# One expert stage of a two-layer model: products of split operands replaced by whole fp32 products, with longer rings

**Profiler page.** The page is one execution under the profiler, slowest core; times in us unless marked ns, Lnnn a source line. Parts: engine busy times, 40 slices in busy tenths (PEclk is TensorE's granted clock), DMA queues, the critical chain, the costliest instruction groups (busy, mean ns, idle before and its releaser), DMA issues. The chain is left out here.

```text
span 2744.5 us, 58262 instructions
## 1 busy us (share of the span) xinstructions
PE 2137.2 (78%) x15684; PEld 1880.7 (69%) x15684; DVE 1828.7 (67%) x5151; ACT 1216.2 (44%) x3865; POOL 1069.7 (39%) x1237
## 2 busy tenths in 40 slices
PE   5577777428778888844888888888888888749988
PEld 4456555327677777634887878787878888649977
DVE  5576767555665555525777777777778777576656
ACT  3111111224334444424666666566656666644422
POOL 3256666550100000026654545454545451140044
PEclk8677777659789999976999999999999999969999
DMA  9876666244334444453322222222222220243354
GB/s 321 311 266 246 232 237 234 84 161 142 105 115 146 146 143 144 141 184 50 53 52 49 51 48 53 49 52 46 52 49 51 52 47 17 90 139 115 124 175 146
DMA packets 222509, 337.31 MB, mean 123 GB/s; under 512 B 27707, under 2 KB 156347, under 8 KB 221115
## 3 DMA queue, kind: packets, MB, share of 16 engines
q1 hardware_dynamic: 168691, 241.20, 26.5%
q0 software_dynamic: 53504, 92.32, 14.2%
HBM read 139.68 MB, written 193.74 MB: 121 GB/s over the span
## 5 line engine op out<-in xcount | busy, mean ns | idle before, releaser
L1869 ACT ACTIVATE ga_probs<-bank,ga_bias 128x128 f32<-128x128 f32 (+1 forms) x512 | 215.6, 435 | 247.7 <-DVE ga_bias L2008 247.5
L320 POOL DMA_INDIRECT first_rows_by_expert<-rf_rows,rf_idx x256 | 264.9, 1035 | 79.9 <-issue 79.9
L444 POOL COPY fe_weight<-fe_xb 128x1 f32 x288 | 57.2, 199 | 544.9 <-DMA fe_xb<-first_rows_by_expert 487.1
L464 PE MATMUL bank<-gu_low,rf_hT_high 128*128 x576 | 184.3, 320 | 90.0 <-DVE fe_gated L574 48.6
L1638 POOL DMA_INDIRECT ga_even_sum<-first_results_by_expert,ga_places_now x128 | 223.5, 1746 | 63.0 <-issue 37.2
L574 DVE SCALAR_TENSOR_TENSOR fe_gated<-fe_silu,fe_weight,bank 128x96 f32<-128x96 f32 x288 | 90.3, 313 | 235.2 <-ACT fe_silu L519 234.1
L1731 PE MATMUL bank<-ga_kr,ga_q 128*128 128x128 f32 (+1 forms) x1024 | 214.2, 333 | 18.3 <-issue 13.2
L464 PEld LDWEIGHTS bank<-gu_low,rf_hT_high 128*128 128x128 f32 x576 | 115.4, 200 | 143.2 <-issue 143.1
L1638 POOL DMA_INDIRECT ga_odd_sum<-first_results_by_expert,ga_places_now x128 | 193.9, 1515 | 39.0 <-issue 38.4
L1877 ACT ACTIVATE ga_probs<-ga_probs,ga_rinv 128x128 f32<-128x128 f32 (+1 forms) x512 | 208.1, 468 | 0.0
L519 ACT ACTIVATE fe_silu<-bank 128x96 f32<-128x96 f32 x288 | 72.3, 251 | 306.4 <-PE bank L464 306.4
(11 more groups left out here) (379 smaller groups left out, 7660.3 us busy)
## 6 DMA issues: line engine op xcount, KB each, us to landing
rows_by_expert<-zeros SPq DMA_DIRECT2D x8, 9472.0 KB, 35.2
fe_xb<-first_rows_by_expert SPq DMA_DIRECT2D x288, 144.0 KB, 2.1
first_results_by_expert<-fe_y SPq DMA_DIRECT2D x288, 128.0 KB, 2.0
ex_xb<-rows_by_expert SPq DMA_DIRECT2D x80, 128.0 KB, 2.0
results_by_expert<-ex_y SPq DMA_DIRECT2D x80, 128.0 KB, 1.7
gu<-in_gu SPq DMA_DIRECT2D x1, 6144.0 KB, 20.8
gu<-in_gu SPq DMA_DIRECT2D x4, 1408.0 KB, 10.4
first_rows_by_expert<-zeros SPq DMA_DIRECT2D x33, 144.0 KB, 1.8
```

Of the source, the lines that this page charges most:

```text
L320: self.nc.gpsimd.indirect_dma_start(out=by_expert[:, :], out_offset=bass.IndirectOffsetOnAxis(ap=self.idx[:, b, k, s:s + 1], axis=0), in_= ...
L464: last = nc.tensor.matmul(gu_banks[b % 2][:, 0:GU0], hT[a][:, b % 2, k, :], gu[c][:, bass.ds(e, 1), k, :], start=((k, a, c) == products[0] ...
L1869: last = nc.scalar.activation(probs[:, r, c], s[:, c], ACT.Exp, bias=bias[:, r, tile:tile + 1], accum_out=rsum[:, r, tile:tile + 1])
```

**Old kernel.**

- median of 3 runs: 2742.94 us (2742.58 to 2745.84)
- profiled execution: 2746.32 us, its span 2744.5 us
- TensorE busy: 2137.2 us (78%)
- VectorE busy: 1828.7 us (67%)
- ScalarE busy: 1216.2 us (44%)
- GpSimd busy: 1069.7 us (39%)
- stage of the first experts, from the barrier to the last weight copy: about 534 to 1194 us
- its first load of a block: 595.05 us

**Reference program.**

```python
x = x + _L0_attn_ref(_layernorm(x), ...)
...
probs = softmax(x @ gate_weight.T)
top_vals, top_idx = top_k(probs, 8)
...                                  # rw: kept shares, renormalised
combine = sum(one_hot(top_idx, 32) * rw[..., None], axis=1)
def body(acc, params):               # once per expert
    w_gu, w_d, ce = params
    gu = x @ w_gu.T                  # 256 -> 192
    g, u = jnp.split(gu, 2, axis=-1)
    h = silu(g) * u
    return (acc + h @ w_d.T * ce[:, None], None)   # 96 -> 256
```

**Modification.** The gate, up and down products of the first experts read whole fp32 operands: one product in the place of three. The high and low copies of the weights and of the block are gone, with the work that made them, and ScalarE's copy of x out of PSUM goes to a ring of three. The rings of loaded blocks and of results go from 4 to 6, and the store of a block stands 10 loads behind its own load instead of 6. VectorE copies all results out of PSUM; before, ScalarE copied every second one. The scatter of the next-to-last routed step moves from the beginning of `first_experts` to the end of the attention.

```diff
-    RING, LAG = 4, 6
+    RING, LAG, TURNED = 6, 10, 3
     WEIGHTS = 8
     LAST = NT // routing.T - 1
     B = LAST % 2
-    PIECES = 4
     EACH_PLACES = 4
     RESULTS_AT = E0 + 16
-    EACH = E0 // PIECES
...
-    gu = sb("gu_high", [P, E0, KT, GU0], F32R), w["gu_low"]
-    down = sb("down_high", [P, E0, C], F32R), w["down_low"]
...
-    hT = [half[:].rearrange("p k (b t) -> p b k t", b=2) for half in routing.hT]
+    xT = sb("xT", [P, TURNED, KT, P])
...
-    h = [sb("h_high", [P, 2, P], F32R), sb("h_low", [P, 2, P], F32R)]
+    hT = sb("hT", [P, 2, P])
...
         routing.inverse_deviation(pool, LAST)
         for k in range(routing.T):
-            routing.scatter(pool, LAST - 1, 1 - B, k, rows_by_expert)
-        for k in range(routing.T):
             routing.scatter(pool, LAST, B, k, rows_by_expert)
...
         def transpose_x(b):
             pe.wait_ge(loaded[b % RING], 16 * (b // RING + 1))
             if b >= 2:
-                pe.wait_ge(hT_ready, b - 1)
+                pe.wait_ge(xT_ready, b - 1)
             for k in range(KT):
                 last = nc.tensor.transpose(tr_banks[b % 2][:, k * P:(k + 1) * P], xb[:, b % RING, k * P:(k + 1) * P], w["ident"][:])
             last.then_inc(tr_ready, 1)
 
         def gate_up(b, e):
-            pe.wait_ge(hT_ready, b + 1)
-            if b < E0:
-                pe.wait_ge(gu_split, b // EACH + 1)
+            pe.wait_ge(xT_ready, b + 1)
             if b >= 2:
                 pe.wait_ge(gated_ready, b - 1)
-            products = [(k, a, c) for k in range(KT) for a, c in HALVES]
-            for k, a, c in products:
-                last = nc.tensor.matmul(gu_banks[b % 2][:, 0:GU0], hT[a][:, b % 2, k, :], gu[c][:, bass.ds(e, 1), k, :],
-                                        start=((k, a, c) == products[0]), stop=((k, a, c) == products[-1]))
+            for k in range(KT):
+                last = nc.tensor.matmul(gu_banks[b % 2][:, 0:GU0], xT[:, b % TURNED, k, :], w["gu"][:, bass.ds(e, 1), k, :],
+                                        start=(k == 0), stop=(k == KT - 1))
             last.then_inc(gu_ready, 1)
...
         def project_down(b, e):
             pe.wait_ge(h_ready, b + 1)
-            if b < E0:
-                pe.wait_ge(down_split, b // EACH + 1)
             if b >= 2:
-                pe.wait_ge(y_ready[b % 2], b // 2)
-            for i, (a, c) in enumerate(HALVES):
-                last = nc.tensor.matmul(y_banks[b % 2][:, 0:C], h[a][0:I0, b % 2], down[c][0:I0, bass.ds(e, 1), :],
-                                        start=(i == 0), stop=(i == len(HALVES) - 1))
-            last.then_inc(down_ready, 1)
+                pe.wait_ge(y_ready, b - 1)
+            nc.tensor.matmul(y_banks[b % 2][:, 0:C], hT[0:I0, b % 2], w["down"][0:I0, bass.ds(e, 1), :],
+                             start=True, stop=True).then_inc(down_ready, 1)
...
         pe.wait_ge(table_ready, 1)
+        pe.wait_ge(weights_loaded, 16 * 2)
+        pe.wait_ge(down_loaded, 16)
...
         def copy_x(b):
             act.wait_ge(tr_ready, b + 1)
-            nc.scalar.copy(hT[0][:, b % 2], tr_banks[b % 2][:, 0:C].rearrange("p (k t) -> p k t", k=KT)).then_inc(high_ready, 1)
+            if b >= TURNED:
+                act.wait_ge(gu_ready, b - TURNED + 1)
+            nc.scalar.copy(xT[:, b % TURNED], tr_banks[b % 2][:, 0:C].rearrange("p (k t) -> p k t", k=KT)).then_inc(xT_ready, 1)
...
-            nc.scalar.copy(h[0][0:I0, b % 2], h_banks[b % 2][0:I0, 0:P]).then_inc(high_h_ready, 1)
-
-        def copy_y(b):
-            act.wait_ge(down_ready, b + 1)
-            if b >= RING:
-                act.wait_ge(y_stored[b % RING], 16 * (b // RING))
-            nc.scalar.copy(y[:, b % RING], y_banks[b % 2][:, 0:C]).then_inc(y_ready[b % 2], 1)
-
-        def high_gu(piece):
-            at = slice(piece * EACH, (piece + 1) * EACH)
-            nc.scalar.copy(gu[0][:, at], w["gu"][:, at]).then_inc(gu_high_ready, 1)
-
-        def high_down(piece):
-            at = slice(piece * EACH, (piece + 1) * EACH)
-            nc.scalar.copy(down[0][0:I0, at], w["down"][0:I0, at]).then_inc(down_high_ready, 1)
-
-        act.wait_ge(weights_loaded, 16 * 2)
-        high_gu(0)
+            nc.scalar.copy(hT[0:I0, b % 2], h_banks[b % 2][0:I0, 0:P]).then_inc(h_ready, 1)
+
         routing.high(act, LAST, banks[0])
-        act.wait_ge(down_loaded, 16)
-        high_down(0)
         routing.exps(act, LAST)
-        for piece in range(1, PIECES):
-            high_gu(piece)
-            high_down(piece)
         copy_x(0)
...
-            if i >= 2 and i % 2:
-                copy_y(i - 2)
...
-        def low_x(b):
-            dve.wait_ge(high_ready, b + 1)
-            nc.vector.tensor_tensor(hT[1][:, b % 2], tr_banks[b % 2][:, 0:C].rearrange("p (k t) -> p k t", k=KT), hT[0][:, b % 2],
-                                    ALU.subtract).then_inc(hT_ready, 1)
...
-        def low_h(b):
-            dve.wait_ge(high_h_ready, b + 1)
-            nc.vector.tensor_tensor(h[1][0:I0, b % 2], h_banks[b % 2][0:I0, 0:P], h[0][0:I0, b % 2], ALU.subtract).then_inc(h_ready, 1)
-
         def copy_y(b):
             dve.wait_ge(down_ready, b + 1)
             if b >= RING:
                 dve.wait_ge(y_stored[b % RING], 16 * (b // RING))
-            nc.vector.tensor_copy(y[:, b % RING], y_banks[b % 2][:, 0:C]).then_inc(y_ready[b % 2], 1)
+            nc.vector.tensor_copy(y[:, b % RING], y_banks[b % 2][:, 0:C]).then_inc(y_ready, 1)
...
-        def low_gu(piece):
-            at = slice(piece * EACH, (piece + 1) * EACH)
-            dve.wait_ge(gu_high_ready, piece + 1)
-            nc.vector.tensor_tensor(gu[1][:, at], w["gu"][:, at], gu[0][:, at], ALU.subtract).then_inc(gu_split, 1)
-
-        def low_down(piece):
-            at = slice(piece * EACH, (piece + 1) * EACH)
-            dve.wait_ge(down_high_ready, piece + 1)
-            nc.vector.tensor_tensor(down[1][0:I0, at], w["down"][0:I0, at], down[0][0:I0, at], ALU.subtract).then_inc(down_split, 1)
...
-        low_gu(0)
         routing.low(dve, LAST, banks[0])
         routing.shift(dve, LAST, banks[2])
-        low_down(0)
         routing.divide(dve, LAST)
...
-        for piece in range(1, PIECES):
-            low_gu(piece)
-            low_down(piece)
-        low_x(0)
-        low_x(1)
         for i in range(BLOCKS0 + 2):
             if i < BLOCKS0:
                 gate(i)
-            if i + 2 < BLOCKS0:
-                low_x(i + 2)
-            if 1 <= i <= BLOCKS0:
-                low_h(i - 1)
-            if i >= 2 and i % 2 == 0:
+            if i >= 2:
                 copy_y(i - 2)
             if i >= RESULTS_AT and (i - RESULTS_AT) % 4 == 0 and (i - RESULTS_AT) // 4 < NT // EACH_PLACES:
                 find_results((i - RESULTS_AT) // 4)
...
             step(STEPS - 1, 1, None, adds=False, look=False)
+            for k in range(routing.T):
+                routing.scatter(pool, STEPS - 2, 0, k, rows_by_expert)
```

More of the change, by code:

```diff
@@ L376, in first_experts @@
     table_ready = sem("table_ready")
[L377 to L380, removed]
     loaded = [sem(f"x_loaded_{r}") for r in range(RING)]
@@ L383, in first_experts @@
     weight_ready = sem("weight_ready")
-    high_ready = sem("high_ready")
-    hT_ready = sem("hT_ready")
+    xT_ready = sem("xT_ready")
     gu_ready = sem("gu_ready")
@@ L389, in first_experts @@
     h_whole_ready = sem("h_whole_ready")
-    high_h_ready = sem("high_h_ready")
     h_ready = sem("h_ready")
     down_ready = sem("down_ready")
-    y_ready = [sem("y_ready_0"), sem("y_ready_1")]
+    y_ready = sem("y_ready")
     y_stored = [sem(f"y_stored_{r}") for r in range(RING)]
@@ L408, in store @@
         def store(b):
-            sp.wait_ge(y_ready[b % 2], b // 2 + 1)
+            sp.wait_ge(y_ready, b + 1)
             sp.dma_start(results_by_expert[(b + 1) * P:(b + 2) * P, :], y[:, b % RING]).then_inc(y_stored[b % RING], 16)
@@ L2697, in program @@
             wf["router_low"] = early.enter_context(nc.sbuf_tensor("router0_low", tables["router0"], F32R))
-            for name, shape in {"gu": [P, E0, KT, GU0], "down": [P, E0, C]}.items():
-                wf[name], wf[f"{name}_low"] = place_twice(early, f"{name}0", shape)
+            wf["gu"] = early.enter_context(nc.sbuf_tensor("gu0", [P, E0, KT, GU0], F32))
+            wf["down"] = early.enter_context(nc.sbuf_tensor("down0", [P, E0, C], F32))
             xout0 = early.enter_context(nc.sbuf_tensor("x_first", [P, 2, 2, C], F32))
```

**Outcome.** The edit saved 3.2% of the run time.

The changed kernel takes 2657.56 us (median of 4, 2653.85 to 2660.26) where the kernel before took 2744.39 us beside it (median of 4). The ratio is 0.9682, 95% interval 0.9665 to 0.9699: 86.8 us less, about twice the 41 us that were forecast, and just inside the range that was given (2655 to 2742 us).

A forecast was written before the change was run, and what follows sets the result against it. The first expert stage's 288 blocks, some 600 of 2744.5 us, were taken to be held by TensorE's gap more than its products. Steady blocks -38, find_results -19, start +16 gave -41: 2702 us, 8 in 10 between 2655 and 2742.

The forecast's parts named there:

- The products cost TensorE about the same: First expert stage, TensorE: products not much cheaper; six rounded ones 0.74 us with first weight wait, two whole ones 0.64.
- I expect it partly filled: First expert stage, TensorE's 0.86 us gap before the gate product shrinks; steady block 1.95 to 1.80 us, about 38 us.
- The rings were taken for a small thing: First expert stage: rings remove hiccups of late loads, counted within the steady block's 0.15 us gain.
- VectorE and find_results: find_results stretch: VectorE loses two subtractions, gains half a copy per block; 2.86 to about 2.2 us, 19 us in all.
- The start costs time: Before the loop: moved scatter adds 20 us ahead of the barrier, splits give back about 4; loop some 16 us later.
- strongest way to a slower kernel: Register load keeps block at 1.95 us, VectorE gives 10, start costs 20, lower clock some 15: 2768 us; slower 0.11.

**Why the prediction was wrong.**

Right direction, half the size: 2702 us were forecast and 2657.56 measured. The main cause of the 87 us is the block of the expert pipeline: its mean over blocks 100 to 288 shrank from 1.97 to 1.70 us. TensorE's products cost it the same as before; what shrank is the time that it stands in front of each gate product, behind the register load for the expert's number and other work of its sequencer, which also handles addresses and waits. From the first down product to the next gate product the median fell from 0.90 to 0.54 us. With the load and the addresses taken from its register left out, the kernel before took 59.9 us less. The second cause is that deeper rings let the DMA issue keep up with the faster blocks (39 us of the result; 13 if added to the split products alone).

- **The products cost TensorE about the same: right.** The forecast took a 256-column fp32 product for 0.42 us and two of 192 columns for 0.64. Two gate products take 0.75 us to the next start where six rounded ones took 0.74. The Trainium skill, "FP8 and Floating Point Precision", section "TensorE Precision Notes", says that true fp32 takes four passes through the array; the trace agrees: a rounded 256-column product starts 0.12 us before the next one, and a whole one, whose two recorded instructions start 0.22 us apart in the changed kernel, holds the engine for about 0.44.

- **"I expect it partly filled": this step failed, by its size.** The forecast saw the gap of TensorE between the down product and the next gate product and suspected the register load in it, but put the whole gain of a steady block at 0.15 us, lateness of loads included, 38 us in all. Measured: 0.27 us over blocks 100 to 288, 0.31 to 0.35 us for an undisturbed block (1.86 to 1.51 or 1.55), and 72 us over all blocks outside the find_results stretch. The gate product starts about 0.5 us after the start of the product ahead of it, 0.57 us before and 0.52 after in the median. Before, that product was the last of three, with 0.11 us of work; now it is the only one, with about 0.44. So the way from the first down product to the gate product fell from 0.86 to 0.47 us. In the sequencer's own records the gate product never starts less than 0.49 us behind the second record of the register load, in either kernel. The profile names VectorE's gating as what released the gate product there; with all of VectorE's work kept and the load and the register's addresses gone, the gap was 0.11 us, so that name was wrong.

  What the load itself is worth, beside the rest of the sequencer's work, is open. In most blocks TensorE's sequencer hardly pauses: 81 of 102 blocks between 860 and 1060 us have no pause over 0.15 us before, at 1.88 us a block, and 76 of 118 in the changed kernel, at 1.53 us. One product in the place of three takes the short records for addresses from six to three a block. So a block may have been as long as this work taken together, and the shorter list may be what made it shorter. The forecast, which reckoned with the time of the products and a partly filled gap, had no term for it.

- **Moving the load did not hide it: unexpected, and shown.** With the load put behind the six gate products of the kernel before, there was a gap of 0.48 us there, and blocks stayed 1.85 us apart. The Trainium skill, "Advanced Engine Details and Errata", section "Sequencer Loop", says that other engine instructions can be read and queued while a control instruction executes. By that rule one would expect the gap to close; here the measurement decides: the sequencer's record of the wait in front of the next transposes (966.47 us) starts only when the last record of the load has ended (966.41).

- **The rings were taken for a small thing: wrong.** The forecast had them only remove hiccups, within the 0.15 us. With rings of four the changed kernel took 2696.2 us, 38.7 more. The likely reason is that TensorE's pace fell below SyncE's. A block cost SyncE 1.61 us from load to load, against 1.86 us on TensorE before and 1.51 after, so a late store or load that could be made up for before no longer can, unless it was issued further ahead. Rings of six on the split products gave 12.6 us. That TensorE no longer sets the pace alone is shown by moving the register load away from the gate product in the changed kernel too: 2662.2 us, no gain, and TensorE's waits for loads rose from 2.7 to 11.0 us in 200. Which of the ring of loads, the ring of results and the later store counts for how much is open.

- **VectorE and find_results: near in size, but not for the reason given.** 19 us were forecast for the stretch in which find_results runs on VectorE beside the blocks, from 2.86 to 2.2 us a block, because VectorE loses two subtractions. It took 2.80 and takes 2.17 over blocks 49 to 85, 23 us less. But with all subtractions kept and TensorE's register load and register addresses left out it took 2.49, and with whole products, no subtractions and rings of four 2.47. The rings give the rest. So no run shows a gain from VectorE's work, and the near hit is in part luck.

- **The start costs time: right.** The forecast was 20 us for the scatter in front of the barrier, 16 net. The profile shows the first load 9 us later, with an attention that ended 3 us earlier in that execution; with the scatter alone put back the changed kernel took 12.5 us less. The first load now stands 82.7 us behind the attention's last store, and 67.0 with the scatter put back. Between the barrier and the first load 3.2 us were given back (60.6 to 57.4), against about 4 forecast for the splits.

- **The clock did not fall.** The forecast's strongest way to a slower kernel needed a less busy TensorE at a lower clock. Its granted clock stayed 1.00 in the steady part (the 2.4 GHz level), and rose from 0.75 to 0.85 in the find_results stretch.

With rings of four, whole products and the moved scatter gave 49 us together (2696.2 against 2745.4 us for the kernel before, measured beside it); the rings gave the other 39 on top.

**What to carry to other kernels.**

A gap that the profile puts down to "issue" or to a wait long since met, in front of work whose address comes from a register, is worth measuring by taking the register load out once. Moving the load may only move the gap. Look too at the sequencer's own records, by line: if they hardly pause, fewer instructions that take an address from the register may help as much as a later load, so one long product can beat three short ones that take the engine the same time. When such a change makes the bounding engine faster, ask what the next engine needs per block (here SyncE's load, register load and store) and give the rings room for it, since they were worth 39 us once the paces were close, and 13 before. Work on one engine moved in front of a barrier of all engines can cost most of its length, even if it had been free behind it: here 12.5 us for a scatter of about 20.

**What the runs showed of the hardware.**

- With a register load on TensorE in between, the next instruction started about 0.5 us after the start of the last product ahead of it, with six products ahead of the load or with one. The load is three records of the sequencer, 0.31, 0.15 and 0.02 us in the median, and from the second of them to the gate product are at least 0.49 us. With the load and the register's addresses gone, products started 0.11 us apart.
- Products that take the address of their weights from a register had records of the sequencer in front: six a block with nine split products, three with three whole ones.
- GpSimd's indirect DMAs took longer beside long VectorE subtractions of two operands in SBUF. In the kernel before, timelines of GpSimd and VectorE:

```profile
568.42 3.19 POOL L320 DMA_INDIRECT first_rows_by_expert<-rf_rows,rf_idx  x1 [0.30 <-issue]
571.91 7.37 POOL L320 DMA_INDIRECT first_rows_by_expert<-rf_rows,rf_idx  x1 [0.30 <-issue]
579.58 2.96 POOL L320 DMA_INDIRECT first_rows_by_expert<-rf_rows,rf_idx  x1 [0.30 <-issue]
```

```profile
570.69 2.28 DVE L598 TENSOR_TENSOR down_low<-down,fe_down_high 96x2048 fp32r<-96x2048 f32 x1
572.89 3.35 DVE L593 TENSOR_TENSOR gu_low<-gu,fe_gu_high 128x3072 fp32r<-128x3072 f32 x1
576.16 2.28 DVE L598 TENSOR_TENSOR down_low<-down,fe_down_high 96x2048 fp32r<-96x2048 f32 x1
578.36 3.35 DVE L593 TENSOR_TENSOR gu_low<-gu,fe_gu_high 128x3072 fp32r<-128x3072 f32 x1
```

  A scatter takes 0.96 us elsewhere and 7.37 us beside them; without the subtractions none of the last sixteen took over 1.73. The Trainium skill, "SBUF — State Buffer", section "SBUF: two separate sides", describes an exclusive lock on a port pair that VectorE and GpSimd share; this agrees with it. Each of these three scatters ends 0.83 or 0.84 us after the end of a subtraction (570.77, the one ahead of the rows, 578.44 and 581.71 us), and ScalarE did nothing from 565 to 585 us. It cost the kernel before little here: its last scatter ended at 592.3 us and the padding at 592.8.
- The attention phase, which the change leaves as it was up to its end, ended between 518.6 and 524.8 us in the profiles of the two kernels and of the one with the scatter put back, and between 513.1 and 530.4 us over all eight. So a few microseconds at the start of the stage are not to be read from one profile of each kernel.
